# Unread float32 products of the identity on TensorE around the two activation scales of a quantised FFN

## The diff under test

A helper issues `n` products of the 128x128 float32 identity with itself into a PSUM bank whose contents are not read afterwards. It is called four times: 56 products behind the last matmul of attention, 14 behind `share_top(0)`, 16 ahead of `share_top(1)` and 34 behind it. The wait for `down_free`, which guards the bank, now stands ahead of the 16. Nothing that is stored changes.

```diff
+def keep_busy(nc, bank, ident, n):
+
+    for _ in range(n):
+        nc.tensor.matmul(bank[:, 0:P], ident[:], ident[:], start=True, stop=True)
+
+
 def attention(nc, t, done, x, ctx_1024, w_gate, w_up, x2_dram, xn_dram, wgu_dram):
...
                             weigh(*u[1:])
                         else:
                             use(u)
+                keep_busy(nc, ob, ident, 56)
...
                 share_top(0)
+                keep_busy(nc, dn[:, 0, :], ident, 14)
                 for n in range(TPG):
                     turn(n)
...
                         ins.then_inc(S["d_scale_full"], 1)
+                pe.wait_ge(S["down_free"], 1)
+                keep_busy(nc, dn[:, 0, :], ident, 16)
                 share_top(1)
-                pe.wait_ge(S["down_free"], 1)
+                keep_busy(nc, dn[:, 0, :], ident, 34)
                 pe.wait_ge(S["copied"], len(TURNS))
```

## What the kernel has to compute

```python
x = x + xcond(ctx_1024, layernorm(x), cond, cond, ...)   # 16 heads, 750 + 224 keys
x = x + ffn(layernorm(x), clip_x, clip_down, w_gate, w_up, w_down)

def act_fake_quant(x, clip):            # one scale for the whole tensor
    scale = sigmoid(clip) * max(abs(x)) / 127
    return clip(round(x / scale), -128, 127) * scale

def ffn(x, clip_x, clip_down, w_gate, w_up, w_down):     # inner size 1408
    xq = act_fake_quant(x, clip_x)
    gate = einsum('bsh,ih->bsi', xq, weight_fake_quant(w_gate))
    up = einsum('bsh,ih->bsi', xq, weight_fake_quant(w_up))
    h = act_fake_quant(silu(gate) * up, clip_down)
    return einsum('bsi,hi->bsh', h, weight_fake_quant(w_down))
```

## The kernel as it stood

| | |
|---|---|
| median of 3 runs | 1516.38 us (1515.13 to 1516.86) |
| profiled execution: its own time, span | 1519.05 us, 1517.3 us |
| PE busy, DVE busy, ACT busy | 1364.2 us (90%), 1173.8 us (77%), 1021.1 us (67%) |
| mean granted clock of TensorE | 0.966 of full |
| granted clock, 1355 to 1372 us | 0.50 |
| granted clock, 1376 to 1458 us | 1.00 |
| granted clock, 1460 to 1464 us | 0.50 |
| granted clock, 1466 to 1476 us | 1.00 |

### Its profile

One profiled execution on the slowest core, in us unless ns is written; L12 is line 12 of the kernel. 1 busy time (PEld: TensorE's weight loads), 2 busy tenths in 40 slices (PEclk: granted clock), 3 DMA queues, 4 the chain that ended last, 5 costly groups with the idle time before them and its releaser, 6 DMA issues. The chain is left out here.

```text
span 1517.3 us, 28850 instructions
## 1 busy us (share of the span) xinstructions
PE 1364.2 (90%) x11489; PEld 924.3 (61%) x11489; DVE 1173.8 (77%) x1923; ACT 1021.1 (67%) x1592; POOL 73.7 (5%) x238
## 2 busy tenths in 40 slices
PE   2596999999999999999999999999999999549777
PEld 2464677667766776677667766776667666435343
DVE  7746788778878887788878887888787777537878
ACT  2637876788678767786787678767776666526770
POOL 0000000100010001000100010000000000000015
PEclk9698999999999999999999999999999999778999
DMA  7015567756675676567665676567664776544222
GB/s 275 8 53 98 94 116 142 140 107 117 140 139 107 117 149 130 113 110 157 129 118 109 148 139 117 109 140 133 125 114 81 136 156 116 102 113 158 50 72 73
DMA packets 493856, 180.13 MB, mean 119 GB/s; under 512 B 468988, under 2 KB 471852, under 8 KB 492700
## 3 DMA queue, kind: packets, MB, share of 16 engines
q1 hardware_dynamic: 493724, 178.29, 57.5%
HBM read 46.92 MB, written 13.89 MB: 40 GB/s over the span
## 5 line engine op out<-in xcount | busy, mean ns | idle before, releaser
L782 ACT ACTIVATE p_parts<-probs,linv 112x974 f16<-112x974 f32 x256 | 278.5, 1106 | 132.1 <-DMA p_t<-p_parts 115.7
L915 DVE SCALAR_TENSOR_TENSOR p_parts<-probs,linv,p_parts 112x974 f16<-112x974 f32 x256 | 305.7, 1229 | 31.5 <-ACT p_parts L782 31.1
L774 ACT ACTIVATE probs<-sc,nbias,scales 112x974 f32<-112x974 f32 x256 | 295.4, 1161 | 42.2 <-DVE p_parts L915 37.7
L904 DVE TENSOR_REDUCE mx<-sc 112x2 f32<-112x1948 f32 x128 | 279.6, 2185 | 54.5 <-PE sc L711 51.1
L641 PE MATMUL pj<-wkv_hi,xt_hi 128*128 128x256 f16 x1024 | 280.8, 274 | 0.0
L642 PE MATMUL pj<-wkv_lo,xt_hi 128*128 128x256 f16 x1024 | 280.3, 274 | 0.0
L643 PE MATMUL pj<-wkv_hi,xt_lo 128*128 128x256 f16 x1024 | 280.2, 274 | 0.0
L641 PE MATMUL pj<-xt_hi,wkv_hi 128*128 128x487 f16 x512 | 190.8, 373 | 0.8 <-DVE xt_lo L880 0.4
L642 PE MATMUL pj<-xt_lo,wkv_hi 128*128 128x487 f16 x512 | 190.3, 372 | 0.0
L643 PE MATMUL pj<-xt_hi,wkv_lo 128*128 128x487 f16 x512 | 189.4, 370 | 0.0
L726 PE MATMUL ob<-p_t,v_hi 128*64 128x224 f16 x2048 | 161.4, 262 | 6.3 <-DVE o_lo L920 6.3
(11 more groups left out here) (175 smaller groups left out, 2179.2 us busy)
## 6 DMA issues: line engine op xcount, KB each, us to landing
rows<-in_ctx SPq DMA_DIRECT2D x8, 1280.0 KB
kv_raw<-in_L_xcond_Wkv SPq DMA_DIRECT2D x4, 1024.0 KB, 8.9
p_t<-p_parts SPq DMA_TRANSPOSE x256, 4.6
rows<-in_x SPq DMA_DIRECT2D x8, 448.0 KB
x_res<-in_x SPq DMA_DIRECT2D x8, 448.0 KB, 3.9
x_scratch<-x_res SPq DMA_DIRECT2D x8, 448.0 KB, 4.2
xn_scratch<-x_res SPq DMA_DIRECT2D x8, 448.0 KB, 4.1
rows<-xn_scratch SPq DMA_DIRECT2D x8, 448.0 KB, 7.4
```

Of the source, the lines that this page charges most:

```text
L774: nc.scalar.activation(probs[0:QT, a, :].rearrange("q (n k) -> q n k", n=2), sc[0:QT, a, :, 0:KH], ACT.Exp, bias=nbias[0:QT, a:a + 1], sca ...
L782: nc.scalar.activation(p_parts[0:QT, a, 0, 0:KEYS], probs[0:QT, a, :], ACT.Copy, scale=linv[0:QT, a:a + 1]).then_inc(p_hi_done, 1)
L904: nc.vector.tensor_reduce(mx[0:QT], sc[0:QT, :, :, 0:KH], AX.XY, ALU.max).then_inc(mx_ready, 1)
L915: nc.vector.scalar_tensor_tensor(p_parts[0:QT, a, 1, 0:KEYS], probs[0:QT, a, :], linv[0:QT, a:a + 1], p_parts[0:QT, a, 0, 0:KEYS], ALU.mul ...
```

## Forecast, written ahead of the run

PE was taken to bound most of the run, but not the two stretches changed. First stretch +2.3 us and second scale +3.3 sum to +5.6, less a little overlap: 1521.8 us predicted, range 1516.5 to 1525.5.

## Measured

Run time stayed within half a per cent, up by 0.42%.

| | median | runs | ratio to before (95%) |
|---|---|---|---|
| before, beside it | 1515.76 us (1514.5 to 1516.86) | 6 | |
| after | 1522.32 us (1519.67 to 1524.24) | 6 | 1.0042 [1.0029, 1.0055] |

The change makes the kernel 0.42% slower, 6.4 us by the ratio. The profiled execution took 1522.35 us, its span 1520.6 us; that of before had 1519.05 and 1517.3. The two spans differ by only 3.3 us. The profiled execution of the kernel before lies about 3 us above that kernel's median, so two spans alone do not give the size; stretches of the two traces, measured from the same instruction, do.

What follows compares the result with a forecast made beforehand.

Steps and rivals of the forecast that it cites:

- the fear that the clock would fall over the sparse transposes: First scale, before the gate/up matmuls: the clock may fall again, so only half the gain is counted, 1.7 us.

## Review

### Why the change costs time, and where the forecast was right

**The cause.** The unread products stand ahead of real work in TensorE's order, and they last longer than the pauses they fill, so the real work starts late: 1.7 to 1.9 us late at the first gate matmul, 4.6 us at the first down matmul, of which the higher clock gives 2.5 back. The kernel with the four batches of 56, 14, 16 and 34 products is 6.4 us slower (0.42% [0.29, 0.55]; 5.6 us when timed again). With 40, 12, 9 and 16 of the same products in the same places it is 1.6 us faster than the kernel before (0.11% [0.02, 0.21]). With the first two batches alone at full count it is 1.8 us slower, with the last two alone 3.0 us; so both scales carry a part. The wait for the PSUM bank, which the change moves ahead of the third batch, costs nothing: with the first two batches alone it is moved too, and the stretch behind it is as long as before (65.30 against 65.48 us).

**The price of one product.** The forecast took 0.24 us, from eight weight loads in 0.97 us for four products of the same shape and type. The trace has 12.67 us for 56, 0.226 each, so the forecast was 6% high. That one reading decided the sign, for at half of it, by the forecast, nearly all 120 would have fitted and the kernel would have ended at 1511.5 us.

**The first scale.** The forecast said: the 56 products make the FFN start 3.7 us late, and the 14 add 0.3. Measured from attention's last matmul, DVE's first FFN instruction came 13.19 us later in place of 10.94: 2.25 us. The 14 added 0.15: the first transpose comes 3.85 us behind that instruction, 3.7 where 12 products stand there and end in time. The first gate matmul came 1.7 to 1.9 us late, since at the high clock the share of the top (the product with ones that hands the largest magnitude to every partition, 0.46 us in place of 0.77) and the transposes gave some back. So this delay was over-estimated, by 0.9 us through the price of 56 products. The rest, about 0.5, the forecast does not break down; in the trace only 0.3 us lie between the last product and the next block.

**What the clock gives back there.** The forecast counted on half of what full speed would give the transposes (0.5 us) and the first 24 gate/up matmuls (2.8), 1.7 us in all. This step failed for the gate/up matmuls. There are eight traces, of the kernel before, of the change (twice) and of five kernels with other counts. These matmuls took 6.39, 6.95 and 6.85 us in the three behind 56 and 14 products, 6.40 us in both behind 40 and 12, and 7.37, 6.15 and 6.16 us in the three with no products there: nothing gained. The forecast had read 7.37 us as what the kernel needs; the other two such traces put it 1.2 us lower. In all eight traces these matmuls start, or soon find themselves, at the low clock. What did hold was the fear that the clock would fall over the sparse transposes: after 16 us of products PE is busy for only 0.89 us in the last 4 us before the gate matmuls, and the granted clock drops from full to half as they begin. With 40 and 12 products there and none at the second scale the time did not change (1.0000 [0.9989, 1.0010]): 0.65 us gained on the way to the first gate matmul, nothing behind it.

The Trainium skill, page "TensorE: Matmul & The Clock Gate", section "What's actually happening", says that "the default state is throttled, and activity releases the throttle". The traces agree: in the kernel before the granted clock is 0.50 behind the pauses of 10.99 and 4.17 us, and 1.00 behind 13 us of products in the kernel after. The same section warns that the phase is run-variable, so that one kernel shows different numbers of slow matmuls; by that, a single trace's 7.37 us is no constant, and the traces agree with 6.15 and 6.16 us for the same instructions.

**The second scale.** The forecast said: the product that shares the top waits 1.5 us, the first down matmul starts 5.6 us late, and the clock returns 2.3 us; net 3.3. Counted from the first matmul of the last gate/up unit, that product comes 5.59 us later in place of 4.13 (+1.5), the first down matmul 13.40 in place of 8.79 (+4.6), and its tile then takes 2.39 in place of 4.92 us (-2.5). At the end of that tile 2.25 us are left in these two traces. The mechanism was right; the term that was too large is the 34 products, which take 7.6 us and not 8.2, and start 0.22 us after the share of the top and not after its full 0.49 us.

**No slack behind it.** The forecast said that the loop of DVE and PE over the 16 down tiles would not take the delay up. It does not: the time from the last unit to the end grows by 2.3 us (67.7 against 65.4, mean of three traces each way, which agree within 0.2) and, with batches that fit, shrinks by as much (63.1, mean of two).

**The sum.** The forecast was +5.6 us, less a little overlap, to 1521.8 us; 1522.32 was measured. By the traces the two stretches give about 2.0 + 2.3 = 4.3 us, where the forecast had 2.3 + 3.3. The first stretch is the mean of the three traces with 56 and 14 products against the mean of the three without products there. The delay was set about 2 us too high at the first scale (4.0 against 2.1 at the first transpose) and 1 us at the second; the gain at the gate/up matmuls, which did not come, offset most of the first. That the forecast for the first stretch comes so close is therefore in part luck, and so is the closeness of the total: it rests on two stretches put at 5.6 us, which the traces put at 4.3. What stays open is the rest, 4.3 against 6.4 and 5.6 us in the two comparisons. The intervals reach down to 4.4 and 3.6 us, so it may be scatter, but both comparisons lie on the same side of 4.3, so this is not shown. Scatter ahead of the change there is: the last matmul of attention, ahead of every added product but with nothing changed before it, starts between 1346.50 and 1351.69 us in the eight traces. The long middle of the FFN is not where it is, with 76.40 to 76.42 us in all eight.

### What to carry to other kernels

Filler, which is work that only keeps an engine's clock up, is free on an in-order engine only while it ends before the next real instruction is released. So count it by the measured price of one (a float32 product of 128 columns: 0.226 us) against the idle time of that one wait, and remember that where all engines meet, every engine waits for it. In this kernel it paid only where dense work followed at once: at the second scale the fitted batches sped up the first down tile by 2.3 us, while at the first one sparse transposes stood between and the clock fell over them or just behind them. Whether products put between the transposes would hold it was not tried. Before such a change is priced, the slow stretch should be seen in more than one trace, because where the clock rises within it moved from trace to trace (7.37, 6.15 and 6.16 us for the same 24 matmuls).

### What the runs showed of the hardware that was not expected

- A float32 product of 128x128 by 128 columns costs 0.226 us back to back at the high clock, in two records. Four bf16 transposes of 128x128 take 0.22 us in the chain (1434 to 1444 us of the kernel before), about 0.055 us each. That is four times as much for float32, and it is what made 120 of them 27 us of work.
- The clock outlived the products by differing times in the same code: after batches of 56 and 14 it fell at the start of the gate/up matmuls in one trace of the change (transposes of 0.36 us throughout), and by the third of the four groups of transposes in the other two traces with these batches (0.36 us for the first two, 0.51 to 0.53 for the last two).
- Filling a pause only in part was enough. With idle gaps of 2.05 us before the first share of the top and 0.60 us before the first down matmul the granted clock stayed at 1.00 across both. It had also been 1.00 across the unfilled gap of 2.45 us in the kernel before, and fell within the unfilled 4.17 us (0.50 from 1459 us on).
